# Q, K and context parts stored in triple, row beside row, and spread by four DMAs in place of twelve

**Profiler page.** One profiled execution on the slowest core, in us unless ns is written; L12 is line 12 of the kernel. 1 busy time (PEld: TensorE's weight loads), 2 busy tenths in 40 slices (PEclk: granted clock), 3 DMA queues, 4 the chain that ended last, 5 costly groups with the idle time before them and its releaser, 6 DMA issues. The chain is left out here.

```text
span 3045.3 us, 62413 instructions
## 1 busy us (share of the span) xinstructions
PE 2756.7 (91%) x23816; PEld 2300.0 (76%) x23816; DVE 2207.9 (73%) x5944; ACT 1040.1 (34%) x1524; POOL 819.3 (27%) x858
## 2 busy tenths in 40 slices
PE   2599999999999999999999999999999999866777
PEld 1488888888888888888888888888888888635666
DVE  2467888888788888888888888888787887632333
ACT  1223333333333333333333333333333333211111
POOL 1000122222222222222222222222222222334333
PEclk9689999999999999999999999999999999958999
DMA  6512333333322222222222222222222221107887
GB/s 185 175 61 87 97 116 108 95 98 95 94 82 83 79 83 86 85 80 80 76 83 85 80 80 85 80 83 85 76 82 74 85 79 37 50 26 175 198 205 169
DMA packets 334502, 293.87 MB, mean 97 GB/s; under 512 B 60765, under 2 KB 329879, under 8 KB 334204
## 3 DMA queue, kind: packets, MB, share of 16 engines
q1 hardware_dynamic: 300412, 270.71, 29.6%
q0 software_dynamic: 33792, 19.17, 3.6%
HBM read 182.18 MB, written 178.81 MB: 119 GB/s over the span
## 5 line engine op out<-in xcount | busy, mean ns | idle before, releaser
L648 ACT ACTIVATE exps<-second 128x1024 f32<-128x1024 f32 x512 | 525.6, 1027 | 785.6 <-PE second L1130 777.4
L543 POOL DMA_INDIRECT expert_slots<-row,sidx x512 | 508.2, 993 | 793.4 <-PE first L1112 556.3
L1210 PE MATMUL mixp<-w_h,r_part_h 128*128 128x256 f32 x3072 | 670.0, 299 | 39.9 <-DVE hid L901 23.8
L817 DVE TENSOR_REDUCE nm<-first 128x4 f32<-128x1024 f32 x512 | 623.0, 1217 | 99.8 <-PE first L1112 99.6
L1210 PE MATMUL mixp<-w_h,r_part_l 128*128 128x256 f32 x3072 | 610.6, 280 | 0.0
L1210 PE MATMUL mixp<-w_l,r_part_h 128*128 128x256 f32 x3072 | 610.3, 280 | 0.0
L1210 PEld LDWEIGHTS mixp<-w_h,r_part_h 128*128 128x128 f32 x3072 | 468.4, 189 | 97.9 <-DVE hid L901 32.9
L1210 PEld LDWEIGHTS mixp<-w_l,r_part_h 128*128 128x128 f32 x3072 | 469.2, 188 | 0.0
L1210 PEld LDWEIGHTS mixp<-w_h,r_part_l 128*128 128x128 f32 x3072 | 468.9, 188 | 0.0
L901 DVE SCALAR_TENSOR_TENSOR x_mem<-mixp,C,x_mem 128x256 f32<-128x256 f32 x768 | 329.6, 476 | 116.4 <-PE mixp L1210 116.0
L901 DVE SCALAR_TENSOR_TENSOR hid<-mixp,C,hid 128x256 f32<-128x256 f32 x704 | 300.6, 474 | 35.8 <-PE mixp L1210 33.8
(11 more groups left out here) (203 smaller groups left out, 3586.4 us busy)
## 6 DMA issues: line engine op xcount, KB each, us to landing
qst<-q_parts SPq DMA_DIRECT2D x768, 64.0 KB
kst<-k_parts SPq DMA_DIRECT2D x768, 64.0 KB
q_parts<-nat_h SPq DMA_DIRECT2D x64, 256.0 KB, 2.6
q_parts<-nat_l SPq DMA_DIRECT2D x64, 256.0 KB, 3.3
exps<-in_wg SPq DMA_DIRECT2D x64, 192.0 KB, 3.0
exps<-in_wu SPq DMA_DIRECT2D x64, 192.0 KB, 3.9
exps<-in_wd SPq DMA_DIRECT2D x64, 192.0 KB, 4.2
expert_slots<-row SPq DMA_DIRECT2D x8, 1284.0 KB, 11.0
```

The costliest lines, as they stand in the source:

```text
L543: pool.e.indirect_dma_start(out=slots_dram, out_offset=bass.IndirectOffsetOnAxis(ap=sidx[b % 2][:, t, k:k + 1], axis=0), in_=row[b % 2][:, ...
L648: act.e.activation(exps[:, j % NU, :, :, :].rearrange("p k t s -> p (k t s)"), second[:, :, :].rearrange("p k s -> p (k s)"), ACT.Exp, sca ...
L817: dve.e.tensor_reduce(nm[u % 2][:, :, 2 * j:2 * j + 2].rearrange("p t k -> p k t"), first[:, :, :].rearrange("p k (t s) -> p k t s", t=TIL ...
L1210: m = pe.e.matmul(mixp[q % 2][:, t * D:(t + 1) * D], src[i][:, dt, t * P:(t + 1) * P], wmix[n][j][:, l, dt, :], start=(k == 0), stop=(k == ...
```

**Starting point.**

| what | value |
|---|---|
| time, median of 3 | 3064.32 us (3053.79 to 3065.41) |
| profiled execution, its own time | 3047.07 us |
| its span, on which all rows are | 3045.3 us |
| TensorE busy | 2756.7 us, 91% |
| VectorE, ScalarE, GpSimd busy | 73%, 34%, 27% |
| DMA in all | 293.87 MB, 334502 packets |
| Q's spreads, K's spreads | 768 issues of 64.0 KB each |
| stores of Q, of K, of context | 128, 64 and 64 issues of 256.0 KB |

**Task.**

```python
# first attention (kind "A" in the kernel): projected q, k, v
q = query @ Wq.T + bq; k = key @ Wk.T + bk; v = value @ Wv.T + bv
scores = jnp.einsum('bhtd,bhsd->bhts', q, k) * scale
attn = jax.nn.softmax(scores, axis=-1)
ctx = jnp.einsum('bhts,bhsd->bhtd', attn, v)
...
# second attention (kind "C"): x and the context are used as they are
scores = jnp.einsum('bqhd,bkhd->bhqk', qh, kh)
weights = jax.nn.softmax(scores, axis=-1)
out = jnp.einsum('bhqk,bkhd->bqhd', weights, vh)
```

**Patch.** The DRAM tensors get a third slot beside each row: for channel d there stand three rows of 256 values, for Q high, low, high, and for K and context high, high, low. Each part that is used twice is stored twice, so a store is three DMAs of 256 KB and not two. A spread of K or Q is then one DMA for each of the two heads of the pairs, over 48 partitions and 192 KB, in place of three over 16 partitions and 64 KB. K's two DMAs are issued ahead of the wait for Q's store, and Q's two after it; before, all twelve came after both waits. The waits' constants follow the new counts.

```diff
+    QUERY_PARTS, KEY_PARTS = zip(*TERMS)
...
-        q_dram = nc.dram_tensor("q_parts", (2 * NB, 2, D, S), F32, kind="Internal").ap()
-        k_dram = nc.dram_tensor("k_parts", (2, NB, 2, D, S), F32, kind="Internal").ap()
+        q_dram = nc.dram_tensor("q_parts", (2 * NB, D, 3, S), F32, kind="Internal").ap()
+        k_dram = nc.dram_tensor("k_parts", (2, NB, D, 3, S), F32, kind="Internal").ap()
...
         def heads_of(src, h, k):
-            return src[h * P:(h + 1) * P, :].rearrange("(n k r) s -> k r n s", k=2, r=HD)[k]
+            return src[h * P:(h + 1) * P, :, :].rearrange("(n k r) m s -> k (r m) n s", k=2, r=HD)[k]
...
+            def store_parts(dst, parts, which, sem_):
+                for m, i in enumerate(which):
+                    sp.e.dma_start(dst[:, m, :].rearrange("(c p) s -> p c s", p=P), parts[i][:, :, :].bitcast(F32)).then_inc(
+                        sem_, 16)
...
-                    for i in range(2):
-                        sp.e.dma_start(q_dram[J, i].rearrange("(c p) s -> p c s", p=P),
-                                       q_nat[i][:, :, :].bitcast(F32)).then_inc(c_q, 16)
+                    store_parts(q_dram[J], q_nat, QUERY_PARTS, c_q)
                 elif what == "spread":
                     layer, b, J, h, u = a
-                    sp.wait_ge(c_q, 32 * (J + 1))
-                    if layer == "A":
-                        sp.wait_ge(c_k, 32 * (b + 1))
-                    else:
-                        sp.wait_ge(c_kc, 32 * (b + 1))
+                    done, ks = (c_k, k_dram[0, b]) if layer == "A" else (c_kc, k_dram[1, b])
+                    sp.wait_ge(done, 48 * (b + 1))
                     if u >= 3:
                         sp.wait_ge(t_s2, 4 * (u - 2))
                     sp.wait_ge(p_const, 2)
-                    ks = k_dram[0 if layer == "A" else 1, b]
-                    for i, r0 in ((0, 0), (1, HD), (0, 2 * HD)):
-                        for k in range(2):
-                            sp.e.dma_start(row_block(q_st[u % 3], k, r0, HD), heads_of(q_dram[J, i], h, k)).then_inc(
-                                c_spread[u % 3], 16)
-                    for i, r0 in ((0, 0), (0, HD), (1, 2 * HD)):
-                        for k in range(2):
-                            sp.e.dma_start(row_block(k_st[u % 3], k, r0, HD), heads_of(ks[i], h, k)).then_inc(
-                                c_spread[u % 3], 16)
+                    for k in range(2):
+                        sp.e.dma_start(row_block(k_st[u % 3], k, 0, K1), heads_of(ks, h, k)).then_inc(c_spread[u % 3], 16)
+                    sp.wait_ge(c_q, 48 * (J + 1))
+                    for k in range(2):
+                        sp.e.dma_start(row_block(q_st[u % 3], k, 0, K1), heads_of(q_dram[J], h, k)).then_inc(
+                            c_spread[u % 3], 16)
...
-                    pe.wait_ge(c_spread[u % 3], 192 * (u // 3 + 1))
+                    pe.wait_ge(c_spread[u % 3], 64 * (u // 3 + 1))
```

More of the change, by code:

```diff
@@ L375, in sync_program @@
                     sp.wait_ge(p_c, b + 1)
-                    for i in range(2):
-                        sp.e.dma_start(k_dram[1, b, i].rearrange("(c p) s -> p c s", p=P),
-                                       ctx_parts[i][:, :, :].bitcast(F32)).then_inc(c_kc, 16)
+                    store_parts(k_dram[1, b], ctx_parts, KEY_PARTS, c_kc)
                 elif what == "store_K":
@@ L381, in sync_program @@
                     sp.wait_ge(v_k, 2 * (b + 1))
-                    for i in range(2):
-                        sp.e.dma_start(k_dram[0, b, i].rearrange("(c p) s -> p c s", p=P),
-                                       k_nat[i][:, :, :].bitcast(F32)).then_inc(c_k, 16)
+                    store_parts(k_dram[0, b], k_nat, KEY_PARTS, c_k)
                 elif what in ("store_A", "store_C"):
@@ L505, in gpsimd_program @@
                     pool.wait_ge(t_vp, b)
-                    pool.wait_ge(c_kc, 32 * b)
+                    pool.wait_ge(c_kc, 48 * b)
                     pool.e.tensor_tensor(ctx_parts[1][:, :, :], ctxT[:, :, :], ctx_parts[0][:, :, :].bitcast(F32),
@@ L592, in scalar_program @@
                     act.wait_ge(t_vp, b)
-                    act.wait_ge(c_kc, 32 * b)
+                    act.wait_ge(c_kc, 48 * b)
                     act.e.copy(ctx_parts[0][:, :, :], ctxT[:, :, :]).then_inc(a_c, 1)
@@ L602, in scalar_program @@
                     act.wait_ge(t_kp, b + 1)
-                    act.wait_ge(c_q, 32 * job_J["A", b])
+                    act.wait_ge(c_q, 48 * job_J["A", b])
                     hi_biased(k_nat, 1, a_k)
@@ L617, in scalar_program @@
                     if what == "q_proj":
-                        act.wait_ge(c_k, 32 * (b + 1))
+                        act.wait_ge(c_k, 48 * (b + 1))
                         hi_biased(q_nat, 0, a_q)
                     else:
-                        act.wait_ge(c_q, 32 * J)
+                        act.wait_ge(c_q, 48 * J)
                         hi(q_nat, a_q)
```

**Forecast.** TensorE was taken to bound the kernel where most halves of the heads are handled; 3.5 + 5.5 + 2 - 2, about 9 us less, gave 3056 us, with 3043 to 3068 us as the range.

**After the run.** The edit hardly moved the run time (-0.38%).

The changed kernel takes 3051.74 us, the median of 22 executions (3042.18 to 3064.04); the kernel before, in as many beside it, 3064.01 us (3049.52 to 3070.61). The ratio is 0.9962, 95% interval 0.995 to 0.9973: 12 us less, within 0.5%.

The account below looks back on a forecast made before the run.

Parts of the forecast that it names:

- The bound on the gain, 29 us, from TensorE's waits for spreads: Whole kernel: quicker spreads can win at most TensorE's waits, 15.24 + 3.53 + 9.57 + 0.9, about 29 us or 1%.
- The last Q: At the last Q's first spread: 1 us of issue and larger transfers landing in 2.8 us, some 3.5 us saved.
- The first half of the heads: At the kernel's start, from first issue to product 10.60 us, of which 5 to 6 us go; 5.5 in the sum.
- 2 us less at a later one: At the third half, where TensorE waited 3.53 us for a spread: perhaps 2 us saved.
- The rival that larger transfers land late at the start: Where DMA share is 0.63: 48-partition transfers and added stores land late, delay weights' loads, 3072 us; 7% for slower.
- The third store, 2 us back on the path, and nothing in the middle: Each wait for a store grows 0.5 to 1 us at both ends, 2 us back; 33.6 MB added don't reach mid-kernel TensorE.
- SyncE's saved time doesn't reach TensorE in the middle: From 300 to 2600 us, spreads landed long before and waits total 0.9 us, so SyncE's saved time wins nothing.
- its largest term: The saving at the first half of the heads, at the start: 5 to 6 us, 5.5 in the sum.

**Why the time came out as forecast, and the reasons only in part.**

**The cause that was shown.** The 12 us (3064.01 to 3051.74 us, ratio to the kernel before 0.9962, 0.995 to 0.9973) come, as far as the runs can resolve it, from issuing a spread as four large DMAs in place of twelve small ones. With four DMAs and the old order of the waits, the ratio was 0.9967 (0.9953 to 0.998). With the triple stores but twelve DMAs it was 0.9993 (0.9978 to 1.0008), with K's DMAs ahead of the wait for Q's store and nothing else 0.9988 (0.9971 to 1.0005): both intervals hold 1. The cleanest pair differs in the spread's DMAs alone, with the triple stores and the old order in both: 3058.62 us with twelve, 3051.3 us with four. With eight small DMAs of 4 KB added to each half of the changed kernel, its large transfers untouched, the gain turned into 1.006 (1.004 to 1.0081), and with twenty-four DMAs it was 1.1271. The clock is not the cause: its mean over the timed executions was 0.962 in twelve of the changed kernel and 0.959 in 29 of the kernel before on the same chip, and among the latter a clock higher by 0.003 goes with about 1 us less.

**The bound on the gain, 29 us, from TensorE's waits for spreads.** The number held, but not for its reason, since those waits are not what was won. Over the whole trace they went from 29.2 to 27.8 us.

**The last Q: 3.5 us less by fewer issues and K's head start, some 1 us of it given back by the third store.** Right in kind, somewhat too large. The wait was 9.57 and 9.52 us in two traces of the kernel before, 7.74 and 7.40 us in two of the changed one: 2.0 us less. The experiments take it apart: the triple stores alone bring it to 10.37 us, four DMAs on top to 9.05 us, and the order alone takes it from 9.5 to 7.88 us.

**The first half of the heads: 5.5 us less, and 2 us less at a later one.** This step failed, and in its sign. The first product came at 44.97 and 45.51 us in the two traces of before, and at 46.84 and 46.35 us in the two of after: 1.4 us later. The forecast took the 4.59 us that SyncE stood at Q's six issues there for the price of six issues. At the last Q a DMA of that form takes 0.46 us, 2.8 us for six, so some 1.8 us of the 4.59 were not the price of the issues but SyncE standing at them, in a stretch in which the DMA engines were busy 79%. SyncE was indeed done 3.1 us sooner, but the data landed no sooner. It isn't the third store either: in the trace with triple stores and twelve DMAs the first product came at 45.70 us, in that with four only for the second half of the second attention (so twelve at this place) at 44.93 us, and in two more with four at this place, with the old order, at 47.10 and 46.91 us. So with four DMAs the data lands later here. Why is not shown: it can be the larger transfers, or the loads behind them, which SyncE now issues 3 us sooner into the same engines (the load of ctxT took 8.6 us to land and not 3.3). The wait of 3.53 us that the forecast put at the third half is that of the second half; in the two traces of each kernel it went from 3.53 and 2.60 us to 2.88 and 2.71 us, a quarter of a microsecond and not 2. The rival that larger transfers land late at the start did come about, but it cost 1.4 us there and did not turn the whole into a loss.

**The third store, 2 us back on the path, and nothing in the middle.** Right as far as can be measured: with triple stores and twelve DMAs the ratio was 0.9993, the wait at the first half 1.0 us longer (16.15 against 15.24 and 15.14 us), and that at the last Q 0.8 us longer. The changed kernel moves 33 MB more, and the DMA share of the middle is up from 0.31 to 0.38.

**SyncE's saved time doesn't reach TensorE in the middle.** This failed, by elimination: the two ends give 0.6 us together, and the gain is 12 us. The forecast said that the spreads there had landed long before their product, and went by TensorE's wait for spreads there, 0.9 us, and by the DMA engines' busy share, 31%. SyncE has ample time on the whole, too: it stood 920 us before the rows of maxima alone. What the forecast didn't look at is the time left at each spread. The spread of the second half of the second attention has 8.3 us from its first issue to the product, twelve issues take 5.6 us of that, and as little as 1.8 us was left for the last one to land. The Trainium skill, DMA: Bandwidth & Descriptors, in its section "Anatomy of one DMA — SWDGE (gpsimd) path", puts the fixed part of a DMA that GpSimd issues at about 2.0 us. SyncE's transfers here come near it: the least from the end of the last issue to the product was 1.8 us with transfers of 64 KB, 1.5 us with 32 KB and 1.4 us with 4 KB. The same page says, in its section "Issuing engines are not separate DMA queues", that the time to initiate a DMA "is usually small relative to the DMA itself". For one DMA the trace agrees, with 0.46 us of issue against 1.8 us or more behind it; but the issues of one queue add up, to 5.6 us for twelve, while the landings overlap. With 4.7 us or more left by four DMAs there is room. With as little as 1.4 us left, after the eight small ones, there were 3.2 us of waits for spreads in the middle and the kernel was 0.6% slower than before; twenty-four DMAs don't fit, and TensorE waited 288.2 us for spreads in all.

**What stays open.** Of the 12 us only about 1 us can be pointed at as waits for a spread in the middle: they were 0.9 us in both traces of the kernel before and nothing in both of the changed one. By which waits the rest reaches TensorE is not shown, and the two ends nearly cancel each other (2.0 us less at the last Q, 1.4 us more at the first product). Two traces of the same kernel before are 19.2 us apart (3045.3 and 3064.5 us), so the rest is not to be read from them. The mean spans of the four traces with twelve DMAs throughout and the three with four are, by stages that are cut at ScalarE's 512 exponentials: to number 24, 257.3 and 260.2 us; from there to number 456, 2149.3 and 2144.2; to the last, 310.0 and 307.8; to the experts, 51.4 and 51.2; the experts, 289.2 and 286.3. That is 7.5 us less in all, most of it in the middle, but each stage varies by as much from trace to trace. Four DMAs at the spread of the second half of the second attention alone brought 0.9989 (0.9971 to 1.0006), at the three other halves alone 0.9982 (0.9963 to 1.0001). So it isn't settled how much comes by that spread and how much by SyncE's queue elsewhere. Nor is it separated whether the smaller number of DMAs counts or their larger form. The forecast was 3056 us, 8 us less (its own terms add up to 9). That it came near is luck in good part: its largest term had the wrong sign, and most of the gain came outside the two ends in which it had put all of it.

**What to carry to other kernels.**

For each transfer that a product waits for, compare the time that its issues take with the time from the first of them to that product, less the time in which the last one lands (1.8 us at the least here); a queue that idles for a third of the run can still be too slow at one place in each turn. Inside that time an issue was nearly free here (1024 fewer saved 12 us, 0.01 us each), and beyond it an issue cost 0.25 us of its 0.46 us (1536 more cost 389 us), so look there first for what fewer and larger DMAs can bring. Where the DMA engines were already busy some 80%, the time that SyncE stood at an issue was not the price of the issue, and taking issues away brought the data no sooner.

**What the runs showed of the hardware that was not expected.**

- An issue on SyncE costs about the same whatever it moves: 0.46 us for 64 KB over 16 partitions, 0.40 to 0.47 us for 192 KB over 48 partitions where the queue is free (two in 0.79 to 0.93 us), 0.36 to 0.51 us for a 256 KB store. A 4 KB transfer from one row costs more, 0.59 us.
- Under a busy load of the DMA engines (0.76 to 0.85 in the stretch from 25 to 50 us) a spread of four DMAs of 192 KB landed 8.2 us after its last issue and one of twelve of 64 KB 3.2 us after it; the product that waited for the four came 1.4 us later than that for the twelve. The loads that follow the spread were issued 3 us sooner with the four, so the form of the transfers isn't shown to be the reason.
- Two traces of one kernel differ by 19.2 us of 3050, with 6.6 us of that in a stretch where TensorE's mean granted clock is 0.99 in both.
